# Key sums and half of the key joining as a block ahead of the gates

## What was changed

The sums of the recurrent keys' exponentials (`rk_sum`: a sum, a reciprocal and two products) and the first two of the four joining steps of the next tile's keys (`keys`) are issued as a block ahead of the gates of tile t - 1. Before, the sums were woven into the gates step by step, and the two joining steps came behind the gates. The first iteration, which has no gates, is as it was, and so is all that the other engines do.

```diff
                     weave(back(t - 1), changes, 1)
                     run(changes)
                     run(rk_prep(t))
-                    summing = rk_sum(t)
-                    weave(gates(t - 1), summing, 1)
-                    run(summing)
+                    run(rk_sum(t))
                     run(islice(keys, 2))
+                    run(gates(t - 1))
                 run(chain(init(t), () if first else r_dot(t), r_delta(t)))
```

## What the kernel has to compute

```python
# attention: rk, rv, rbeta are projections of the normalised input, 8 heads of 32
q = sum_norm(elu_p1(q)); k = sum_norm(elu_p1(k))      # elu + 1, divided by the sum
rk = softmax(rk)
def rec_step(carry, inp):
    R, h = carry
    zt, kt, vt, bt = inp
    q_rec = softmax(h)
    v_old = einsum('bhij,bhj->bhi', R, kt)
    R = R + (bt * (vt - v_old))[..., :, None] * kt[..., None, :]
    h = zt + einsum('bhij,bhj->bhi', R, q_rec)
    return (R, h), h
...
# experts
topk_vals, topk_idx = top_k(x @ gate_w + gate_b, 2)
topk_w = softmax(topk_vals)
h = relu(einsum('bsh,ehf->bsef', x, w1) + b1)
expert_out = einsum('bsef,efh->bseh', h, w2) + b2      # weighted by topk_w, added, normalised
```

## Baseline

| what | before |
| --- | --- |
| time, median of three runs (lowest to highest) | 2592.07 us (2584.1 to 2593.51) |
| the profiled execution: its time, its span | 2604.24 us, 2602.2 us |
| mean granted clock of TensorE, share of full | 0.835 |
| DVE busy | 2281.7 us, 88% |
| TensorE busy, matmuls | 1890.5 us, 73% |
| ScalarE busy | 896.1 us, 34% |
| GpSimd busy | 385.0 us, 15% |
| DVE waiting at the logits' copy (L962) | 54.5 us in 15 waits |
| TensorE waiting at the turning of the gates (L1288) | 136.6 us in 16 waits |

### Profiler output for the unedited kernel

How to read it: one execution, slowest core, us unless ns; L and a number is a source line. 1 busy time by engine, 2 the same in 40 slices (tenths; PEclk the granted TensorE clock), 3 DMA queues, 4 the chain that set the end, 5 groups by cost and what they waited for, 6 DMA issues and landing times. The chain is left out here.

```text
span 2602.2 us, 37174 instructions
## 1 busy us (share of the span) xinstructions
PE 1890.5 (73%) x13746; PEld 1159.0 (45%) x13746; DVE 2281.7 (88%) x4671; ACT 896.1 (34%) x1920; POOL 385.0 (15%) x261
## 2 busy tenths in 40 slices
PE   6864567868686868868686868678686868686765
PEld 4631453626253443626263544536272634445351
DVE  3749879999998999999999989999998999999981
ACT  2531223333333434333333434243333434342212
POOL 0000003020211203030202102030302112030303
PEclk8955688979796989979797969889796979798877
DMA  3000002020211102020201111020202111120202
GB/s 79 1 1 17 5 13 68 16 66 22 56 31 26 47 23 61 18 66 22 66 22 48 32 31 49 16 69 19 66 22 58 30 34 40 32 54 17 70 1 74
DMA packets 101029, 96.70 MB, mean 37 GB/s; under 512 B 38894, under 2 KB 67855, under 8 KB 100625
## 3 DMA queue, kind: packets, MB, share of 16 engines
q1 hardware_dynamic: 100850, 94.33, 14.3%
HBM read 80.64 MB, written 13.63 MB: 36 GB/s over the span
## 5 line engine op out<-in xcount | busy, mean ns | idle before, releaser
L515 POOL TENSOR_TENSOR gx<-xT,gb 128x512 f32<-128x512 f32 x256 | 384.3, 1504 | 2197.9 <-DMA gb<-g_rows 1546.2
L1294 PE MATMUL h_ps<-prod,ident 128*128 128x128 f32 x2304 | 322.1, 300 | 166.8 <-DVE prod L929 166.8
L1339 PE MATMUL l_pair<-gx,w 64*128 64x512 f32 x1024 | 320.9, 702 | 96.2 <-POOL gx L515 54.1
L1294 PEld LDWEIGHTS h_ps<-prod,ident 128*128 128x128 f32 x2304 | 297.6, 210 | 193.8 <-DVE prod L929 191.1
L1572 ACT ACTIVATE hT<-l_pair 128x1024 f32<-128x1024 f32 x256 | 263.5, 1029 | 293.5 <-PE l_pair L1339 293.5
L1294 PE MATMUL h_ps<-zprod,ident 128*128 128x128 f32 x2304 | 293.5, 282 | 6.3 <-DVE zprod L890 5.0
L1294 PEld LDWEIGHTS h_ps<-zprod,ident 128*128 128x128 f32 x2304 | 269.3, 193 | 57.6 <-issue 24.0
L1353 PE MATMUL y_ps<-hT,w 128*64 128x512 f32 x1024 | 291.2, 648 | 0.1
L910 DVE TENSOR_TENSOR prod<-rk,eh 128x384 f32<-128x384 f32 (+6 forms) x224 | 252.6, 1169 | 27.0 <-ACT eh L1621 27.0
L1199 PE MATMUL ring_ps<-oT,slowT 64*128 64x512 f32 x256 | 121.5, 1036 | 137.2 <-ACT kqT L1514 114.8
L1167 PE MATMUL ring_ps<-slowT,oT 64*128 64x256 f32 (+1 forms) x768 | 185.5, 456 | 36.8 <-ACT v L1491 21.9
(11 more groups left out here) (205 smaller groups left out, 2759.2 us busy)
## 6 DMA issues: line engine op xcount, KB each, us to landing
gb<-g_rows SPq DMA_DIRECT2D x256, 256.0 KB, 4.0
raw<-gram_rows SPq DMA_DIRECT2D x128, 64.0 KB, 2.3
gram_rows<-exT SPq DMA_DIRECT2D x496, 16.0 KB, 1.8
out_h<-h_all SPq DMA_DIRECT2D x16, 256.0 KB, 2.8
kqT<-in_dft SPq DMA_DIRECT2D x1, 1536.0 KB
w<-in_L_ffn_w SPq DMA_DIRECT2D x3, 512.0 KB
g_rows<-gT SPq DMA_DIRECT2D x16, 64.0 KB, 1.5
prod<-in_phase SPq DMA_DIRECT2D x1, 864.0 KB
```

The lines of the kernel that those rows point to most:

```text
L515: pool.tensor_tensor(gx[e % 2][:], xT[:], gb[slot][:, e % CHUNK, :], ALU.mult).then_inc(gx_ready, 1)
L1294: mm = T_.matmul(h_ps[half][:, 0:HH * DH], ident[:], src[:, half * HH:(half + 1) * HH, j, :], start=(j == 0 and not last), stop=(j == m - ...
L1339: mm = T_.matmul(l1_ps[a], w1[rows, e, :], gx[e % 2][rows, :], start=True, stop=True)
```

## A guess before measuring

The prediction took DVE, busy in 88% of the span, to bound the kernel. To the kernel before it added 12 us for DVE's later arrival and 2 us for late TensorE: 2606 us, range 2594 to 2621.

## On the chip

Slower: a run takes 0.55% more time than it did.

The changed kernel took 2607.83 us in the median of 20 runs (2584.95 to 2626.16), the kernel before 2591.73 us in 20 runs (2578.24 to 2603.2). The ratio is 1.0055, with a 95% interval of 1.0036 to 1.0074: slower by 9 to 19 us, 14 us in the middle. A ratio here comes from the fast runs alone (the changed kernel's run of 2626.16 us is left out) and is not the quotient of the two medians, which is 1.0062. The profiled execution took 2607.72 us, its span is 2605.9 us, the mean granted clock 0.832.

A forecast was written before the change was run, and what follows sets the result against it.

The forecast's parts named there:

- The weave costs 0.95 us per tile when it is given up: DVE's block before the recurrence: five gate steps and the sums take 5.0 us apart, 4.09 woven, so 0.95 more.
- The sums first recover only 0.15 us of the wait: DVE's 3.02 us wait for gate logits: the sums' exponentials end about 0.2 us before it, so some 0.15 us is recovered.
- DVE so comes 0.8 us later per tile, 12 us in all: DVE reaches the recurrence about 0.8 us later in 15 tiles: 12 us, all on the path that sets the end.
- TensorE's slack is just used up, and it may be late in some tiles, 2 us: Expert products before the recurrence: gates end 3.2 us later, using up 2.39 us spare plus 0.8; 2 us over all.
- With GpSimd's products later, one stretched operation less per tile might bring the time to 2595: DVE operations beside GpSimd's products, starting 3.2 us later: one stretch less per tile returns 0.7 us, ending near 2595 us.

## Looking back

### Why the prediction was right, and where its steps were off

The kernel became slower by 14 us (ratio 1.0055, 1.0036 to 1.0074; in a second comparison 1.0057), where 2606 us and slower had been forecast; 2607.8 us were measured. The main cause is DVE time: DVE bounds the kernel, it has the same 4671 operations, and they keep it busy for 2299.4 us, not 2281.7. The weave that was given up takes 0.98 us more per tile (0.78 of it busy time, the rest short gaps), and operations that run beside GpSimd's products take 0.55 us more. Some 0.6 us per tile came back in a shorter wait. The weave's price shows in the times too: with the joining ahead of the gates, the kernel took 1.0006 of before with the sums woven and 1.0055 with the sums as a block; with the joining moved to the very front it took 0.9887 and 0.9928.

- **The weave costs 0.95 us per tile when it is given up.** Right. The sums and the first five gate steps took 4.09 us woven and 3.46 + 1.61 = 5.07 us apart; in the mean of 14 tiles the work of the block rose from 15.01 to 16.0 us. (The 4.31 us of the fourteen other gate steps, from which 0.31 us each was read, hold 0.28 us of waiting for ScalarE.) In a chain of dependent short steps each waits for the one before (0.32 us apart, of which 0.29 busy), while woven ones overlap their ends: the sum of the exponentials started at 1248.80, when the copy of the logits that began at 1248.59 had 0.08 us to go. The page VectorE: DVE Perf Modes of the Trainium skill (The DRAIN you can't avoid) says that a next operation starts once the pipe is empty, and earlier where nothing holds it back; the trace agrees with its second part.
- **The sums first recover only 0.15 us of the wait.** Mis-sized. Over two traces of each kernel the wait in the block, from the key maxima to the scaled values, fell from 3.74 us to 3.11 us, by 0.63. In tiles with the same pattern of TensorE's clock it was the 0.15 to 0.2 foreseen (3.33 us before, 3.16 after). But in 15 of 28 tiles of the changed kernel TensorE had kept the full clock (2.4 GHz) until less than 5 us before the block; the wait was then 2.3 to 2.4 us. In all 28 tiles of before it had a stretch at half (1.2 GHz) between 23 and 10 us before the block, and the wait was 2.6 to 7.0 us. Whether the change brings this about or only chance was not settled; such tiles came up, 3 and 5 of 14, when only the sums stood as a block and when only the joining came ahead.
- **DVE so comes 0.8 us later per tile, 12 us in all.** The sum held, by two misses that cancel, and that the forecast came within 2 us of the measured time is luck: from the four traces a whole tile is 0.78 us longer ((144.57 + 144.32 - 143.88 - 143.45) / 2), that is 0.98 of work and 0.56 of stretched operations, less 0.63 of wait and small rests. Fourteen times that is 10.9 us, and the last tile's block is 1.3 us longer: 12.2 us, inside the measured 9 to 19. What lies ahead of tile 1 and behind the last block differed by 9.2 and 4.3 us between the two traces of the kernel before, so it says nothing here.
- **TensorE's slack is just used up, and it may be late in some tiles, 2 us.** This did not happen as foreseen. Where the waits are alike the gates did end 3.1 us later, but the first expert product followed them after 8.9 us in place of 10.0, because GpSimd's first product now ran beside a DVE reduction and not beside a multiplication (1.27 us, not 2.26). TensorE still waited 1.15 us for DVE in the tile near 1240 us, where it had been 2.39, and DVE's wait for TensorE's sums of h was 19.3 and 19.8 us in all in two traces, where it had been 20.3 and 16.3: 1.2 us more in the mean, no clear change.
- **With GpSimd's products later, one stretched operation less per tile might bring the time to 2595.** The mechanism is real, and its sign was the opposite: the time by which DVE operations were stretched, between the scaled values u and the recurrence's first maximum, rose from 6.69 to 7.25 us per tile (mean of two traces). One multiplication of 128x512 went from 0.68 us to 1.22 in the median, while the one before it went back from 1.61 to 0.69; a short scaling between the two was now held up too. Put ahead of the gates alone, with the weave kept, the joining raised the stretched time by as much, 0.5 us, but in other operations, the first products of key rows; with the joining left behind the gates and only the weave undone, it fell by 0.5 us. This goes with each half alone measuring nothing (1.0007 and 1.0006, both within 0.25%) while the two together cost 0.55%: the undone weave's 1.0 us was half paid back as long as the joining stood behind the gates, and no longer when it stood ahead. Why the stretched time falls in the one order and moves to other operations in the other was not isolated; that the halves' shorter waits (3.31 and 2.96 us) helped to even them out is read from one trace each.

What the prediction did not see is the larger matter. The joining is work that fills a wait only where it stands ahead of it. The changed kernel has the sums, which need ScalarE's exponentials, at the head of the block, so DVE waited ahead of them as it had ahead of the logits, and the joining, whose inputs lay ready in most tiles, came after the wait. With the joining moved to the head of the same blocks the kernel took 2579.58 us (0.9928, 0.9908 to 0.9948), and with the weave kept as well 2565.36 us (0.9887, 0.9856 to 0.9918).

### What to carry to other kernels

When a block is moved ahead of a wait, ask of each of its parts what it waits for itself: the first part sets where the wait stands, and only what stands before that can fill it. Weaving two chains of short dependent operations is worth measuring by the time from the first start to the last, not by the sum of busy times (here 4.09 us against 5.07). And where two engines hold each other up, moving one by 2 or 3 us changes the time of operations that the diff does not touch; test the halves of a change, and both together, before adding up their prices.

### What the runs showed of the hardware that was not expected

- The wait set by TensorE's clock varies from tile to tile in the same program: in the two traces of the kernel before, between 2.6 and 7.0 us, with the same work (15.01 us in the mean) in both. A wait read from one tile is a poor price.
- A DVE multiplication beside a GpSimd product was held up by 1.1 us (1.75 for 0.68 us), while the reductions beside the same products kept their time (0.95 us for 768 elements in both kernels).
